# Encoder in eight groups of four sequences with token-major f32 second products, its inputs in quarters, and key scaling as one GpSimd product

## The diff under test

- **Inputs in quarters.** pka is loaded in two parts (its first 230 columns, then the rest, after pkb); x in quarters of four pairs. Session numbers are read several at once without a check; ACT gathers four, SP the other 28, behind the quarter of x. SP waits for the first quarter to land before it goes on. POOL clears `wgat` in two parts and checks all 32 numbers in a loop of its own.
- **First layer** as one f32 product per pair of masked `wgat` and `xc`; no f16 parts.
- **Second layer** as one f32 product per pair with `w2` as the weights and 512 columns of `hbuf`: token-major, two pairs in one bank. A group is two pairs. DVE adds the bias and masks a group in one pass (`masked_output`, with masks that POOL makes), PE turns it in four transposes, ACT copies it to `condT`, PE projects it down. `xmid` is still made in two halves. `hbuf` has four buffers. Angles, sines and rope tables are spread between the groups.
- **alpha** comes from Exp and a reciprocal instead of Sigmoid.
- **Keys.** The scaling of a key is one POOL product with the inverse norms broadcast over each head, after the sum of the next key. `KV_ORDER` has three keys ahead of the first value and three values ahead of key 8; the split of slot 1 comes ahead of key 0, that of slot 2 at value 5.

```diff
-KV_ORDER = [("k", 0), ("k", 1)] + [t for n in range(6) for t in (("v", n), ("k", n + 2))] + \
-    [("v", 6), ("v", 7), ("k", 8), ("k", 9)] + [t for n in range(8, 14) for t in (("v", n), ("k", n + 2))] + [("v", 14), ("v", 15)]
+KV_ORDER = [("k", 0), ("k", 1), ("k", 2)] + [t for n in range(5) for t in (("v", n), ("k", n + 3))] + \
+    [("v", 5), ("v", 6), ("v", 7), ("k", 8), ("k", 9), ("k", 10)] + [t for n in range(8, 13) for t in (("v", n), ("k", n + 3))] + \
+    [("v", 13), ("v", 14), ("v", 15)]
...
+GROUPS, QUARTER = 8, 4
+LANDED = 16 * (2 * QUARTER + 2)
...
@@ sync
-            sp.dma_start(pka[:, :], t["packa"]).then_inc(s_pka, 16)
+            head = COL_A["wdown"][0]
+            sp.dma_start(pka[:, 0:head], t["packa"][:, 0:head]).then_inc(s_pka, 16)
...
+            load_x(0)
+            sp.wait_ge(s_ids, 16)
+            sp.wait_ge(s_wz, 1)
+            gather(sp, SP, QUARTER, QUARTER)
+            sp.wait_ge(s_gather[0], LANDED)
             sp.dma_start(pkb[:, :], t["packb"]).then_inc(s_pkb, 16)
...
+            sp.dma_start(pka[:, head:], t["packa"][:, head:]).then_inc(s_pkr, 16)
+            sp.wait_ge(s_wz, 2)
+            for q in range(1, 4):
+                load_x(q)
+                gather(sp, SP, 2 * QUARTER * q, 2 * QUARTER)
...
-            for q in range(4):
-                gather(sp, 0, q)
             sp.dma_start(x2T[:, :, :], t["xT"].rearrange("(k p) n -> p k n", p=P)).then_inc(s_xT, 16)
@@ gpsimd
+            def scale_key(n):
+                pool.wait_ge(s_kr2, n + 1)
+                pool.wait_ge(s_add, n + 1)
+                x = heads(ab[:, n % 4, 0, :])
+                pool.tensor_tensor(x, x, bc(kms[:, n, :], 2, [P, REP, D]), ALU.mult).then_inc(s_kn, 1)
+
...
                     pool.tensor_tensor(ab[:, n % 4, 0, :], ab[:, n % 4, 0, :], ab[:, n % 4, 1, :], ALU.add).then_inc(s_add, 1)
+                    if n >= 1:
+                        scale_key(n - 1)
+                elif n == 13:
+                    scale_key(KTILES - 1)
@@ vector
+            def masked_output(g):
+
+                dve.wait_ge(s_co, 2 * g + 2)
+                dve.wait_ge(s_wz, 6 + g)
+                after(dve, s_ct, g - 1)
+                dve.scalar_tensor_tensor(out=cm[:, g % 2, :], in0=bank(2 + g % 2), scalar=b2col[:, :], in1=maskg[:, g, :],
+                                         op0=ALU.add, op1=ALU.mult).then_inc(s_masks, 1)
...
-                for r in range(REP):
-                    x = ab[:, n % 4, 0, D * r:D * r + D]
-                    dve.tensor_scalar(x, x, kms[:, n, r:r + 1], None, ALU.mult).then_inc(s_kn, 1)
@@ tensor
+            first_layer(0)
+            for g in range(GROUPS):
+                first_layer(2 * g + 1)
+                second_layer(2 * g)
...
+                if g >= 1:
+                    turn_output(g - 1)
+                if g < GROUPS - 1:
+                    first_layer(2 * g + 2)
+                second_layer(2 * g + 1)
...
+                    down(g - 1)
+            turn_output(GROUPS - 1)
+            down(GROUPS - 1)
```

More of the change, by code:

```diff
@@ L406, in head_major, with gather @@
             return part[:, :, HALF * h:HALF * h + HALF].rearrange("p r (b s) -> p b r s", s=S)
[L408 to L414, removed]
+        def gather(eng, kind, first, count):
+            q = first // (2 * QUARTER)
+            sessions = nc.values_load_multi_w_load_instructions(
+                ints[0:1, first:first + count], engines=(kind,), min_val=0, max_val=SESS - 1,
+                skip_runtime_bounds_check_because="POOL checks all of them in a loop of its own")[1]
+            for n, session in enumerate(sessions):
+                p, j = (first + n) // 2, (first + n) % 2
+                eng.dma_start(wgat[S * j:S * j + S, p, CHID * j:CHID * j + CHID],
+                              t["wsess"][ds(session, 1), :, :].rearrange("a c h -> c (a h)")).then_inc(s_gather[q], 16)
         @block.sync
@@ L717, in _ @@
             act.wait_ge(s_wz, 1)
-            for q in range(4):
-                gather(act, 1, q)
+            gather(act, mybir.EngineType.Activation, 0, QUARTER)
             act.wait_ge(s_pka, 16)
[L722 to L739, removed]
+            act.activation(idle[:, 0:1], A("chan"), ACT.Gelu)
@@ new lines, in _ @@
+            act.wait_ge(s_masks, 7)
+            for g in range(GROUPS):
+                for p in range(2 * g, 2 * g + 2):
+                    act.wait_ge(s_h1, p + 1)
+                    if p >= 4:
+                        act.wait_ge(s_co, p - 3)
+                    act.activation(hbuf[:, p % 4, :], bank(p % 2), ACT.Gelu, bias=bias1[:, p:p + 1]).then_inc(s_g1, 1)
+                if g >= 1:
+                    channel_major(g - 1)
+                    if g == 1:
+                        act.wait_ge(s_pkb, 16)
+                        act.wait_ge(s_pkr, 16)
+                    act.activation(tapw[:, g - 1, :], G("ident"), ACT.Copy, scale=A("convx")[:, DCONV + g - 1:DCONV + g]).then_inc(s_al, 1)
+                if g == 5:
+                    middle(0)
+                    act.wait_ge(s_ang, 2)
+                    for n in range(2):
+                        act.activation(trig[:, n], trig[:, n], ACT.Sin).then_inc(s_al, 1)
+                    act.activation(idle[:, 1:2], A("chan"), ACT.Gelu)
@@ L747, in _ @@
                 act.activation(wbc[rows, DCONV:], A("convbbc", 3 * DST), ACT.Copy).then_inc(s_al, 1)
-            act.wait_ge(s_pkb, 16)
-            for n in range(DCONV):
-                act.activation(tapw[:, n, :], G("ident"), ACT.Copy, scale=A("convx")[:, DCONV + n:DCONV + n + 1]).then_inc(s_al, 1)
+            middle(1)
+            act.activation(negA[:, :], A("alog"), ACT.Exp).then_inc(s_al, 1)
+            act.activation(alpha[:, 0:1], A("gate1"), ACT.Exp, scale=-1.0).then_inc(s_al, 1)
             def split_weights(n, par):
```

272 lines of the change are left out of this document (142 added, 130 removed).

## The program it belongs to

```python
# encoder: per sequence, weights chosen by its session id
xm  = x * (arange(32) < channel_counts)          # mask of input channels
h   = gelu(einsum('bct,bch->bht', xm, W_sess[session_ids]) + b_sess[session_ids])
out = (einsum('bht,hs->bst', h, W2) + b2) * (arange(512) < seq_lens)
# down projection, two passes of a Hydra (convolution, two-way scan, gate), up projection
xmid = gelu(out @ w_down.T + b_down);  h = hydra(hydra(xmid));  x = x + out + up(mix(xmid, h))
# attention with a paged cache: q, k, v, rms norm of q and k per head, rope
k = rope(rmsnorm(x @ Wk.T) * k_norm_w);  q = rope(rmsnorm(x @ Wq.T) * q_norm_w);  v = x @ Wv.T
# 32 sequences x 32 query heads over 512 cached and 32 new keys, page numbers from a table
# output projection, then a small feed-forward with a top-8 selection
```

## Baseline

| | |
|---|---|
| three runs | 1292.27, 1295.21, 1297.16 us; median 1295.21 |
| the profiled execution | 1292.95 us, span of its instructions 1291.2 us |
| busy, share of the span | PE 92%, DVE 71%, ACT 57%, POOL 51% |
| mean granted TensorE clock | 0.963 of full |
| DMA | 207.55 MB, 161 GB/s over the span |

### Profiler output for the unedited kernel

How to read it: one execution, slowest core, us unless ns; L and a number is a source line. 1 busy time by engine, 2 the same in 40 slices (tenths; PEclk the granted TensorE clock), 3 DMA queues, 4 the chain that set the end, 5 groups by cost and what they waited for, 6 DMA issues and landing times.

```text
span 1291.2 us, 32917 instructions
## 1 busy us (share of the span) xinstructions
PE 1182.8 (92%) x9497; PEld 773.4 (60%) x9497; DVE 918.1 (71%) x1980; ACT 740.8 (57%) x1693; POOL 653.8 (51%) x1104
## 2 busy tenths in 40 slices
PE   0778898979899999799999999999999999999995
PEld 0444655434455555388888888888888884444442
DVE  4846585889878888788888888888888875242345
ACT  1225555445557765477777777777777774131223
POOL 3612003534458884677777777777777740000020
PEclk9968999989999999799999999999999999999997
DMA  6300001547867764677877777777777779744001
GB/s 139 124 1 1 1 0 65 180 132 237 285 204 216 223 188 115 157 193 200 226 205 212 208 210 209 210 211 211 211 211 209 210 219 284 207 119 133 1 1 66
DMA packets 152926, 207.55 MB, mean 161 GB/s; under 512 B 16545, under 2 KB 106913, under 8 KB 152610
## 3 DMA queue, kind: packets, MB, share of 16 engines
q1 hardware_dynamic: 133746, 180.86, 50.0%
q10 hardware_dynamic: 19120, 25.96, 6.5%
HBM read 154.33 MB, written 52.43 MB: 160 GB/s over the span
## 4 chain that ended last, share of the span: by engine, by line
PE 84%; DVE 6%; issue 3%; ACT 3%; ACTq 1%; POOL 1%; DMA 1%; POOLq 0%; DVEq 0%
PE psum L1729 15%; PE psum L1806 13%; PE psum L1835 13%; PE psum L1886 13%; PE psum L1820 9%; PE psum L1743 2%; PE psum L1838 2%; PE psum L1587 2%; PE psum L1632 2%; PE psum L1818 2%; DVE ab L1345 1%; PE psum L1626 1%; PE psum L1808 1%; PE psum L1606 1%; DVE condT L1185 1%
## 5 line engine op out<-in xcount | busy, mean ns | idle before, releaser
L1729 PE MATMUL psum<-w,x 128*128 128x512 f16 x1152 | 265.9, 383 | 7.6 <-issue 4.1
L1440 DVE CUSTOM_DVE_ANT_0 prob<-psum,mask,nrow 128x544 f32<-128x544 f32 x256 | 199.4, 779 | 89.4 <-PE psum L1808 86.6
L666 POOL TENSOR_SCALAR prob<-prob,ri 128x544 f32<-128x544 f32 x256 | 184.3, 720 | 108.2 <-DVE ri L1447 99.4
L1806 PE MATMUL psum<-kring,q 128*128 128x512 f16 x768 | 224.6, 383 | 5.1 <-DMA q<-q_s 2.9
L992 ACT ACTIVATE phi<-psum 128x512 f16<-128x512 f32 (+1 forms) x256 | 166.0, 649 | 105.5 <-PE psum L1820 105.4
L1835 PE MATMUL psum<-phi,vring 128*128 128x128 f16 x2048 | 206.7, 219 | 1.7 <-DVE plo L1453 1.7
L1453 DVE TENSOR_TENSOR plo<-psum,phi 128x512 f16<-128x512 f32 (+1 forms) x256 | 193.6, 757 | 13.0 <-ACT phi L992 5.0
L984 ACT ACTIVATE prob<-prob,mx 128x544 f32<-128x544 f32 x256 | 191.7, 749 | 13.2 <-DVE mx L1440 6.6
L631 POOL COPY kring<-KT 128x256 f32 x512 | 188.2, 399 | 14.3 <-issue 6.8
L1729 PEld LDWEIGHTS psum<-w,x 128*128 128x128 f16 x1152 | 113.4, 99 | 130.3 <-issue 14.2
L1835 PE MATMUL psum<-plo,vring 128*128 128x128 f16 x1024 | 184.7, 219 | 0.0
(11 more groups left out here) (280 smaller groups left out, 1965.2 us busy)
## 6 DMA issues: line engine op xcount, KB each, us to landing
vring<-vc_s SPq DMA_DIRECT2D x512, 128.0 KB, 3.1
q_s<-stage SPq DMA_DIRECT2D x16, 1024.0 KB, 5.6
o_s<-oring SPq DMA_DIRECT2D x32, 512.0 KB, 2.6
q<-q_s SPq DMA_DIRECT2D x31, 512.0 KB, 3.3
oland<-o_s SPq DMA_DIRECT2D x8, 1792.0 KB, 11.7
KT<-in_vc ACTq DMA_DIRECT2D x32, 256.0 KB, 3.1
vc_s<-KT ACTq DMA_DIRECT2D x32, 256.0 KB, 4.1
wland<-in_wqT SPq DMA_DIRECT2D x8, 1024.0 KB, 8.4
```

The source lines that it names most:

```text
L666: pool.tensor_scalar(prob[:, slot, :], prob[:, slot, :], ri[:, slot:slot + 1], PSCALE, ALU.mult, ALU.mult).then_inc(s_pn, 1)
L1440: dve.tensor_tensor_reduce(out=prob[:, slot, :], in0=score(k), in1=mask[:, k // 8 % 2, :], scale=nrow[:, k // 8 % 2, group(k):group(k) + 1 ...
L1729: mm = pe.matmul(out, lhsT=lhsT, rhs=rhs, start=(k == 0 and a + b == 0), stop=(k == KC - 1 and a == 1))
L1806: pe.matmul(s[:, 0:LC].rearrange("p (a c) -> p a c", c=S), lhsT=q, rhs=kring16[:, par, 0:NPP, l, S * g:S * g + S], start=m == 0, stop=m == 2)
```

## On the chip

| | before | after |
|---|---|---|
| median | 1293.74 us (1291.48 to 1297.16, 4 runs) | 1256.86 us (1255.40 to 1261.01, 4 runs) |
| profiled execution, span | 1292.95 us, 1291.2 us | 1257.83 us, 1256.0 us |
| mean granted clock | 0.963 | 0.969 |

What follows compares the result with a forecast made beforehand. With the chain nearly all TensorE from the first query on, the changed kernel was taken as bound by SP's page checks: first query at 287.8 instead of 331.7, so 1292.95 - 43.9 = 1249.0 us, range 1237 to 1267.

Steps and rivals of the forecast that it cites:

- the wall: Keys and values: SP's page checks, ending at 217 us, hold value stores and weights; key 8 at 236.5, gain 43.9, not 61.
- Start: Encoder start: first quarter landed at about 8 us, masked at 9, so the encoder begins near 9 instead of 33.4.
- goes on at 20.7: Encoder: PE, worked up to pair 3, waits about 2.8 us for group 0's drain and continues at 20.7 us.
- Group of 4.95 us: Encoder: each group of two pairs costs PE 4.95 us, with products at 0.87 us each at the full clock.
- PE idles about 3 us: Encoder, group 5: ACT's xmid, Sin and Gelu tables and two sines leave PE idle about 3 us.
- Hydra, "carried over": The two Hydra passes, from the copy into u to the first key: taken as unchanged at 113.5 us.
- Keys and values alone, 98 us: First key to first query, without the wall: 98 us instead of 112.3, 5.62 us per key and value.
- it stops binding at 190: Keys and values: the wall of page checks no longer holds anything once the keys start at 190 us.
- The checks binding nothing: Rival, chance 0.12: page checks hold nothing, as the table lands some 15 us sooner or stores overtake loads; 61 us gained, 1232.
- The half clock: Rival, chance 0.15: PE stays at 1.2 GHz in the encoder; u at 93, keys at 207, 1266 us.
- GpSimd's pace: Keys and values, two rivals: POOL sets 7.5 us a pair, 1262 (0.07); from 10.2 us a pair, no faster (0.02).

Runs made afterwards that it cites:

- e1: The changed kernel without SP's loop of 32 turns that checks the page numbers: 1256.97 us, 1 run.
- e4: The changed kernel with the old order of key and value tiles and old places of the weight splits, scaling left on POOL: 1257.25 us, 4 runs.
- e6: The changed kernel with POOL's clearing of M held until DVE's first convolution step of Hydra: 1253.37 us, 1 run.
- e7: The changed kernel with the two sines and their table loads moved from group 5 to group 6: 1253.88 us, 1 run.
- e12: The changed kernel with encoder products ordered two first-layer, two second-layer, as in e10, but each product keeping its own wait: 1249.08 us, 5 runs.
- e2: The changed kernel with four more turns of SP's page-check loop, 21.6 us in all: 1268.35 us, 1 run.
- kv_part_alone: The kernel before with only the key and value part changed (tile order, earlier weight splits, scaling on GpSimd): 1283.82 us, ratio 0.993, 6 runs.
- all_mended: The changed kernel with e6, e7 and e10 together, and DVE's split of the first query weights moved behind value 13: 1248.94 us, 5 runs.
- e10: The changed kernel with encoder products two first-layer, two second-layer, one wait per two, and the transposes of `cols` behind pair 3: 1248.35 us, 4 runs.
- e3: The changed kernel with a key's scaling given back to VectorE as four products per key: 1261.26 us, 4 runs.

## Looking back

### Why the prediction held, and where it missed

The step that failed is the one in bold in the forecast, the wall: the page checks did not bind. The range held by luck, since other stretches lost 25 us, more than the 17 that the wall was to take. Without it the prediction had 61 us; less 13.5 in the encoder, 5.2 in Hydra and 6.5 in keys and values that is 35.8, against 35.2 in the traces. Step by step:

- **Start.** The first quarter was right to 0.8 us (product at 8.2 for 9), the checks on POOL too (masks from 14.10). That PE "goes on at 20.7" failed: 25.3 for the first turn, 4.6 us. I had priced the second quarter's landing and the four masks, and the first pairs at the full clock. PE ran them at the half clock (3.78 us for two products at 8.23), and in this trace waited 2.6 us more for the rest of pka. In e1, e4, e6 and e7, with the same code, pka lands sooner and PE waits for nothing from its first product to its first turn, which is still at 22.8 to 23.2.
- **Group of 4.95 us.** Mis-sized: 5.78. The price of a product came from seven alike in a row (14 records), 0.87 us each; the products that alternate took 1.05 and 1.00. e12 shows that it is no cost of waits. Over five groups 4.2 us.
- **"PE idles about 3 us" at the sines.** The pause was 2.28 us, but 3.1 us of half clock came behind it. I had treated the clock as one rival for the whole encoder (1266 us); it was a toll at the start and behind some of the pauses.
- These three make 11.9 of the 13.5 us by which u was later than forecast (72.6 for 59.1). The pause itself was 0.7 us shorter than its 3, so that 2.3 us are left, which I have not placed.
- **Hydra, "carried over".** Failed by 5.2 us. 1.3 us are a later start of the products of `Rm` (91.53, 18.9 us behind u, for 17.7), with the convolution step 6.17 us behind u for 4.51, which e6 ties to the clearing of `M`. 3.4 us are two blocks of products at the half clock (5.40 for 3.70 at 91.53, 5.38 for 3.71 at 114.41), and 0.6 lie in the second pass. Most of it is no property of the change: e1 with the same code has 115.0 us there, e2 118.5.
- **Keys and values alone, 98 us.** Mis-sized by 6.5: the pair of 5.62 and the vanished wait at key 8 were right. The waits for a scaling stand after k2 and k9, as named, not after k10, and at the turn of k14, which was not named. They came to 7.5 us for 5, and two of them brought 3.3 us of half clock. kv_part_alone shows the same 104.5 without the encoder.
- **The wall.** All of its links were right, as e2 shows. Its end was 9 us off (207.7 for 217), and that it binds was wrong, since the keys came 18.7 us later than forecast; with the end at 217 they would just have cleared it too. The prediction had written "it stops binding at 190", and the keys started at 191.3. With the end at 207.7 it comes back when they start before some 180: all_mended, with keys at 177.4, waits 7.43 us for a value store, e12, at 180.3, only 1.3 (e10, at 178.9, not at all, so that the bound is known to some 2 us).
- **Rivals.** The checks binding nothing (0.12) came true in its effect, but not by its condition (the table landed 3 us sooner, not 15, and no store overtook a load) and not with its time of 1232, which needed keys at 172.6. The half clock came true in part, in places; of the reason given for it, that the encoder's pairs before never left it, the trace of before has the contrary (the f16 products behind the first down projection took 0.38 us for 0.63, from 69.5 to 74). GpSimd's pace was no limit: 1.04 us a product. Against VectorE its place is worth 2.2 us from key to query in e3's trace, and nothing that the times can tell. The rule of the Trainium skill that the prediction weighed (GPSIMD Engine Reference, section 4.1, Engine selection) points the other way; here the four scalings of VectorE take up to 3.41 us beside POOL's other products, against 0.88 alone.

### What to carry to other kernels

Take the price of a product from a row with the same neighbours and shape, not from a block of equal ones, and put products of 64 weight columns that write different halves next to each other. Price each pause of TensorE twice, once for itself and once for half-clock products that may stand behind it: those of 2.12 and 2.34 us were followed by twelve products at 4.4 us, that of 3.06 was not. Before a wall is called the bound, ask how late the work may be before it binds, and test it from both sides: take the suspected work away, then add a little, as e1 and e2 do; the second shows it even where it does not bind yet.

### What was not expected of the hardware

- Two f32 products of 64 columns of weights each, one behind the other into the two halves of a bank, took 1.08 us together, one alone 1.07 (1.98 and 1.97 at the half clock). With a wait between them they took 1.33, in a group as long.
- A DVE scaling of 128x4 took 3.53 us beside a POOL clearing of 128x4096, 0.17 us alone, while products of three operands with a scalar beside the same clearing kept their 0.76 us.
- Four scalings of 128x128 took 0.88 us alone and 2.48 to 3.41 beside POOL's products; one POOL product for all four took 1.04 us, and 3.09 beside DVE's 128x2048 split.
- Of one and the same code, different executions ran different blocks at the half clock: Hydra took 115.0 us in e1 and e10 and 118.7 in the changed kernel, e7 and e12.
